# Prologue of a two-layer feature-interaction kernel: first-layer weights in four parts, and another order of the first tile

## What was changed

- The weights of layer 1 and their transposed copy are loaded, and summed, in four parts (chunks 0 to 3, 4 to 7, 8 to 11, 12 to 16), with tile 0's slots between them. `w1t` is staged in `hrep` instead of z. VectorE sums part 0 from SBUF; of parts 1 to 3 ScalarE first copies `w1t` into PSUM (`acc1`).
- In tile 0's layer 1 every chunk of VectorE is an instruction with its own signal; VectorE makes 4, 2, 2 and 3 chunks of units 0 to 3 and GpSimd 0, 2, 2 and 1. TensorE takes chunks of units 0 and 1 in turn, and sums in `acc2`.
- TensorE begins layer 1 of tile 1 (in `acc1`) without waiting for tile 0's relu; that wait stands ahead of layer 2.
- The relu and the stores of tile 0 come one unit earlier on ScalarE, its pooling after unit 3.
- On the queues: bias, wfc and bfc go out from ScalarE; tile 1's slot 4 goes ahead of its slots 0 to 3; of `w2` the first 8 chunks are loaded where all 32 were, and the other 24 behind the load of `hrep`.

```diff
--- before.py
+++ after.py
@@ -65,6 +65,11 @@
 RING = 4
 OPERANDS = 3
 V_CHUNKS = (3, 2, 3, 3)
+
+FIRST_V = (4, 2, 2, 3)
+
+W2_FIRST = 2 * BLK
+W1_PARTS = [(0, 4), (4, 8), (8, 12), (12, 17)]
 DMA = 16
 
 
@@ -117,7 +122,7 @@
         out_s = sb("out_s", [HALVES, PAIRS * TILE_B])
 
 
-        w1t_s = z[:, RING - 1].rearrange("p c t -> p (c t)")[:, 0:(C1 + 1) * FEAT].rearrange(
+        w1t_s = hrep[:, 1].rearrange("p c t -> p (c t)")[:, 0:(C1 + 1) * FEAT].rearrange(
             "p (c o) -> p c o", o=FEAT)
 
         operand = [ctx.enter_context(nc.psum_tensor(f"operand{b}", [P, W], F32))
@@ -125,13 +130,17 @@
         acc1 = ctx.enter_context(nc.psum_tensor("acc1", [P, T], F32))
         acc2 = ctx.enter_context(nc.psum_tensor("acc2", [P, T], F32))
 
+
+        w1t_p = acc1[:, :].rearrange("p (c o) -> p c o", o=FEAT)
+
         h_dram = nc.dram_tensor("h_scratch", [2, HROWS, W], F32, kind="Internal").ap()
 
         weights_loaded = sem("weights_loaded")
-        w1_loaded = sem("w1_loaded")
+        w1_loaded = [sem(f"w1_loaded{i}") for i in range(BLK)]
+        w1t_copied = sem("w1t_copied")
         w1_summed = sem("w1_summed")
         w2_loaded = sem("w2_loaded")
-        w1_rest_loaded = sem("w1_rest_loaded")
+        w2_rest_loaded = sem("w2_rest_loaded")
 
         x_first = [sem(f"x_first{a}") for a in range(BLK)]
         xa_loaded = [sem(f"xa_loaded{i}") for i in range(2)]
@@ -231,28 +240,36 @@
                     sp.dma_start(dst[0:FEAT], xg[0:FEAT, :]).then_inc(diag_loaded, DMA)
                     sp.dma_start(dst[FEAT:DIAG], xg[odd:FEAT:2, :]).then_inc(diag_loaded, DMA)
 
+            def load_w1(part):
+                lo, hi = W1_PARTS[part]
+                sp.dma_start(w1s[:, lo:hi, :], w1[:, lo:hi, :]).then_inc(w1_loaded[part], DMA)
+                sp.dma_start(w1t_s[:, lo:hi, :], w1t[:, lo:hi, :]).then_inc(w1_loaded[part], DMA)
+
 
             load_slot(0, 0, BLK)
             load_slot(0, 0, 0)
-            sp.dma_start(w1s[:, 0:BLK, :], w1[:, 0:BLK, :]).then_inc(w1_loaded, DMA)
-            sp.dma_start(w1t_s[:, 0:BLK, :], w1t[:, 0:BLK, :]).then_inc(w1_loaded, DMA)
-            for slot in range(1, BLK):
-                load_slot(0, 0, slot)
+            load_w1(0)
+            load_slot(0, 0, 1)
             load_slot(0, 0, BLK + 1)
-            sp.dma_start(w1s[:, BLK:, :], w1[:, BLK:, :]).then_inc(w1_rest_loaded, DMA)
-            sp.dma_start(w1t_s[:, BLK:, :], w1t[:, BLK:, :]).then_inc(w1_rest_loaded, DMA)
-            for slot in range(BLK + 2, SLOTS):
-                load_slot(0, 0, slot)
+            load_w1(1)
+            load_slot(0, 0, 2)
+            load_slot(0, 0, 3)
+            load_slot(0, 0, BLK + 2)
+            load_w1(2)
+            load_slot(0, 0, BLK + 3)
+            load_w1(3)
             load_diag(0)
-            sp.dma_start(bias_s[:, :], bias).then_inc(weights_loaded, DMA)
-            sp.dma_start(wfc_s[:, :, :], wfc).then_inc(weights_loaded, DMA)
-            sp.dma_start(bfc_s[:, :], bfc).then_inc(weights_loaded, DMA)
-            for slot in range(SLOTS):
+            load_slot(1, 1, BLK)
+            for slot in range(BLK):
                 load_slot(1, 1, slot)
-            sp.dma_start(w2s[:, :, :], w2).then_inc(w2_loaded, DMA)
+            for slot in range(BLK + 1, SLOTS):
+                load_slot(1, 1, slot)
+            sp.dma_start(w2s[:, 0:W2_FIRST, :], w2[:, 0:W2_FIRST, :]).then_inc(w2_loaded, DMA)
             sp.wait_ge(zd_ready, 1)
             load_diag(1)
             load_h(0, 0, STORE_DMAS * DMA, None)
+            sp.dma_start(w2s[:, W2_FIRST:, :], w2[:, W2_FIRST:, :]).then_inc(w2_rest_loaded, DMA)
+
             def step(s, parity, half):
                 if is_last(s):
                     return
@@ -295,13 +312,16 @@
                                           accum_out=pooled[:, layer, g, b:b + 1])
                 last.then_inc(done, 1)
 
-            def layer1_end(g, parity, half):
+            def layer1_relu(g, parity, half):
 
                 act.wait_ge(zd_used, g + 1)
                 if not (fixed(g) and g == 0):
                     act.wait_ge(h1_stored, g * (STORE_DMAS * DMA))
                     act.wait_ge(h1_pooled, g)
-                act.activation(h1[:, :], acc1[:, :], ACT.Relu, bias=bias_s[:, 0:1]
+                else:
+                    act.wait_ge(weights_loaded, W_DMAS * DMA)
+                acc = acc2 if fixed(g) and g == 0 else acc1
+                act.activation(h1[:, :], acc[:, :], ACT.Relu, bias=bias_s[:, 0:1]
                                ).then_inc(h1_ready, 1)
                 act.wait_ge(h1_ready, g + 1)
 
@@ -314,7 +334,6 @@
                     act.dma_start(h_dram[parity, FEAT:HROWS, cols],
                                   h1[h * FEAT + BLK:h * FEAT + BLK + KS * BLK, :]
                                   ).then_inc(h1_stored, DMA)
-                pool_rows(0, g, h1, h1_pooled)
 
             def layer2_end(g, s):
 
@@ -326,10 +345,19 @@
                                           accum_out=pooled[:, 1, g, b:b + 1])
                 last.then_inc(h2_ready, 1)
 
+            act.dma_start(bias_s[:, :], bias).then_inc(weights_loaded, DMA)
+            act.dma_start(wfc_s[:, :, :], wfc).then_inc(weights_loaded, DMA)
+            act.dma_start(bfc_s[:, :], bfc).then_inc(weights_loaded, DMA)
             for b in range(BLK):
                 act.wait_ge(xb_loaded[0][b], SLOT_DMAS * DMA)
                 fill(-1, b, BLK + b, 0)
-            act.wait_ge(weights_loaded, W_DMAS * DMA)
+                if b > 0:
+
+                    lo, hi = W1_PARTS[b]
+                    act.wait_ge(w1_loaded[b], 2 * DMA)
+
+                    act.wait_ge(w1_summed, b)
+                    act.copy(w1t_p[:, 0:hi - lo, :], w1t_s[:, lo:hi, :]).then_inc(w1t_copied, 1)
 
             def step(s, parity, half):
                 last = is_last(s)
@@ -338,8 +366,10 @@
                         act.wait_ge(xb_loaded[1 - parity][i],
                                     (half + 1 + (1 if parity else 0)) * (SLOT_DMAS * DMA))
                         fill(s, i, BLK + i, 1 - parity)
-                        if fixed(s) and s == 0 and i == BLK - 2:
-                            layer1_end(0, 0, 0)
+                        if fixed(s) and s == 0 and i == 1:
+                            layer1_relu(0, 0, 0)
+                        if fixed(s) and s == 0 and i == BLK - 1:
+                            pool_rows(0, 0, h1, h1_pooled)
                         continue
                     if i == ONE and fixed(s) and s == 0:
                         for a in range(BLK):
@@ -351,7 +381,8 @@
                     if i == ONE + 1 and not (fixed(s) and s == 0):
                         layer2_end(s - 1, s)
                     if i == ONE + BLK and not last:
-                        layer1_end(s + 1, 1 - parity, half + (1 if parity else 0))
+                        layer1_relu(s + 1, 1 - parity, half + (1 if parity else 0))
+                        pool_rows(0, s + 1, h1, h1_pooled)
 
             run(act, step)
             act.wait_ge(z_used, number(PAIRS - 1, UNITS - 1) + 1)
@@ -366,6 +397,10 @@
         def chunks(i):
 
             return V_CHUNKS[i % BLK]
+
+        def first_chunks(i):
+
+            return range(BLK - FIRST_V[1], BLK) if i == 1 else range(FIRST_V[i])
 
         def vectors(s, i, parity, lo, hi):
 
@@ -385,23 +420,38 @@
                                   operand[buffer][:, :].unsqueeze(1).broadcast_to((P, many, W)),
                                   ALU.mult).then_inc(zv_ready, 1)
 
-
-            dve.wait_ge(w1_loaded, 2 * DMA)
-            dve.tensor_tensor(w1s[:, 0:BLK, :], w1s[:, 0:BLK, :], w1t_s[:, 0:BLK, :], ALU.add
-                              ).then_inc(w1_summed, 1)
+            def sum_w1(part):
+                lo, hi = W1_PARTS[part]
+                if part == 0:
+                    dve.wait_ge(w1_loaded[0], 2 * DMA)
+                    other = w1t_s[:, lo:hi, :]
+                else:
+                    dve.wait_ge(w1t_copied, part)
+                    other = w1t_p[:, 0:hi - lo, :]
+                dve.tensor_tensor(w1s[:, lo:hi, :], w1s[:, lo:hi, :], other, ALU.add
+                                  ).then_inc(w1_summed, 1)
+
+            def first_make(i, a):
+
+                chunks_here = first_chunks(i)
+                dve.tensor_tensor(z[:, i, a, :], xs[:, 0, a, :], operand[at(-1, i)[1]][:, :],
+                                  ALU.mult
+                                  ).then_inc(zv_ready if a == chunks_here[-1] else zv_first, 1)
+
+
+            sum_w1(0)
             dve.wait_ge(operand_ready, 1)
-            many = chunks(0)
-            for a in range(many):
+            for a in first_chunks(0):
                 dve.wait_ge(x_first[a], SLOT_DMAS * DMA)
-                dve.tensor_tensor(z[:, 0, a, :], xs[:, 0, a, :], operand[0][:, :], ALU.mult
-                                  ).then_inc(zv_ready if a == many - 1 else zv_first, 1)
-            dve.wait_ge(w1_rest_loaded, 2 * DMA)
```

(92 more changed lines are left out.)

## What the kernel has to compute

```python
def reference(r_x, W1, b1, W2, b2, Wfc, bfc):      # r_x 512 x 64 x 64, all float32
    x0, h, xs = r_x[:, :, None, :], r_x, []
    for W, b in ((W1, b1), (W2, b2)):               # W 64 x 4096
        z = (x0 * h[:, None, :, :]).reshape(512, 64 * 64, 64)
        h = relu(einsum('oc,bcd->bod', W, z) + b[None, :, None])
        xs.append(h)
    pooled = sum(concatenate(xs, axis=1), axis=2)
    return pooled @ Wfc.T + bfc
```

## Baseline

| what | before |
|---|---|
| time, median of 3 runs | 1387.57 us (1387.03 to 1389.08) |
| the profiled execution's own time | 1388.64 us |
| its span in the profile | 1386.8 us |
| TensorE (PE) busy | 1356.8 us, 98% |
| VectorE (DVE) busy | 1180.0 us, 85% |
| GpSimd (POOL) busy | 1189.4 us, 86% |
| ScalarE (ACT) busy | 546.8 us, 39% |
| mean granted TensorE clock | 0.993 |

### Profiler output for the unedited kernel

One profiled execution on the slowest core, in us unless ns is written; L12 is line 12 of the kernel. 1 busy time (PEld: TensorE's weight loads), 2 busy tenths in 40 slices (PEclk: granted clock), 3 DMA queues, 4 the chain that ended last, 5 costly groups with the idle time before them and its releaser, 6 DMA issues.

```text
span 1386.8 us, 18961 instructions
## 1 busy us (share of the span) xinstructions
PE 1356.8 (98%) x6276; PEld 484.4 (35%) x6276; DVE 1180.0 (85%) x389; ACT 546.8 (39%) x1427; POOL 1189.4 (86%) x420
## 2 busy tenths in 40 slices
PE   5799999999999999999999999999999999999998
PEld 1233333333333333333333333333333333333332
DVE  7588988888988889888889888888888888888875
ACT  2334344434344344344344444343443443443432
POOL 6588989888888889898889898988888888888983
PEclk9899999999999999999999999999999999999999
DMA  9656655655656666566566556566566555565520
GB/s 349 166 165 188 195 168 171 181 168 177 200 158 181 173 171 192 182 172 181 155 191 191 172 171 185 160 178 200 165 173 180 179 177 186 169 185 161 162 72 1
DMA packets 59269, 240.95 MB, mean 174 GB/s; under 512 B 9718, under 2 KB 9974, under 8 KB 55030
## 3 DMA queue, kind: packets, MB, share of 16 engines
q1 hardware_dynamic: 51446, 228.69, 55.8%
q10 hardware_dynamic: 7808, 12.07, 3.0%
HBM read 228.66 MB, written 12.06 MB: 174 GB/s over the span
## 4 chain that ended last, share of the span: by engine, by line
PE 96%; DMA 2%; DVE 1%; SPq 0%; ACT 0%; ACTq 0%; issue 0%
PE acc L477 96%; DMA hrep<-h_scratch 1%; DMA z<-w1t 1%; DVE z L384 0%; DVE w1s L399 0%; SPq L213 0%; ACT h L324 0%; DMA h_scratch<-h 0%; ACTq L312 0%; SPq L224 0%; PE acc L530 0%; ACTq L314 0%; DVE pooled L417 0%; ACT h L304 0%; ACT h L359 0%
## 5 line engine op out<-in xcount | busy, mean ns | idle before, releaser
L477 PE MATMUL acc<-z,w2s 128*64 128x512 f32 x4096 | 889.1, 594 | 10.4 <-DVE z L384 7.8
L384 DVE TENSOR_TENSOR z<-hrep,operand 128x3072 f32<-128x3072 f32 (+1 forms) x256 | 779.7, 3085 | 135.8 <-DMA hrep<-h_scratch 77.2
L428 POOL TENSOR_TENSOR z<-hrep,xs 128x1024 f32<-128x1024 f32 (+1 forms) x256 | 742.1, 2927 | 107.0 <-PE acc L477 61.8
L288 ACT COPY operand<-xs 128x1024 f32<-128x1024 f32 x384 | 386.2, 1014 | 656.7 <-DVE z L384 375.9
L477 PEld LDWEIGHTS acc<-z,w2s 128*64 128x64 f32 x4096 | 315.9, 137 | 578.2 <-issue 565.4
L477 PE MATMUL acc<-z,w1s 128*64 128x512 f32 x2048 | 450.0, 597 | 15.6 <-DVE z L396 8.0
L428 POOL TENSOR_TENSOR z<-xs 128x1024 f32<-128x1024 f32 (+1 forms) x128 | 372.7, 2933 | 73.9 <-PE acc L477 62.6
L384 DVE TENSOR_TENSOR z<-xs,operand 128x2048 f32<-128x2048 f32 (+1 forms) x127 | 391.4, 3085 | 47.0 <-ACT operand L288 36.9
L477 PEld LDWEIGHTS acc<-z,w1s 128*64 128x64 f32 x2048 | 158.4, 138 | 300.9 <-issue 291.8
L294 ACT ACTIVATE h<-h 128x64 f32<-128x64 f32 x256 | 61.7, 243 | 77.6 <-issue 77.6
L324 ACT ACTIVATE h<-acc,bias_s 128x64 f32<-128x64 f32 x248 | 73.9, 322 | 12.8 <-PE acc L477 12.8
(11 more groups left out here) (8 smaller groups left out, 3.5 us busy)
## 6 DMA issues: line engine op xcount, KB each, us to landing
xs<-xp SPq DMA_DIRECT2D x256, 512.0 KB, 3.3
hrep<-h_scratch SPq DMA_DIRECT2D x32, 1680.0 KB
diag<-x SPq DMA_DIRECT2D x64, 256.0 KB, 3.8
diag<-x SPq DMA_DIRECT2D x64, 128.0 KB, 3.6
h_scratch<-h ACTq DMA_DIRECT2D x64, 128.0 KB
hrep<-h_scratch SPq DMA_DIRECT2D x32, 240.0 KB
hrep<-h_scratch SPq DMA_DIRECT2D x32, 128.0 KB
h_scratch<-h ACTq DMA_DIRECT2D x64, 56.0 KB
```

The lines of the kernel that those rows point to most:

```text
L288: act.copy(operand[at(s, i)[1]][:, :], xs[:, x_parity, slot, :]).then_inc(operand_ready, 1)
L384: dve.tensor_tensor(z[:, place, 0:many, :], vectors(s, i, parity, 0, many), operand[buffer][:, :].unsqueeze(1).broadcast_to((P, many, W)), ...
L428: pool.tensor_tensor(z[:, place, lo:BLK, :], vectors(s, i, parity, lo, BLK), xs[:, x_parity, slot, :].unsqueeze(1).broadcast_to((P, BLK - ...
L477: mm = pe.matmul(acc[h * FEAT:(h + 1) * FEAT, :], weights[0:count], values[:, h * T:(h + 1) * T], start=first, stop=last)
```

## Timing with the edit

New time over old: 0.9975, so close to no change.

| | before | after |
|---|---|---|
| time, median of 8 runs each | 1387.42 us (1386.85 to 1389.08) | 1384.03 us (1383.44 to 1385.16) |
| ratio, 95% interval | | 0.9975 (0.9965 to 0.9986) |
| the profiled execution's own time, its span | 1388.64, 1386.8 us | 1383.44, 1381.6 us |
| PE, DVE, POOL, ACT busy | 1356.8, 1180.0, 1189.4, 546.8 us | 1355.9, 1176.4, 1186.9, 547.9 us |
| mean granted TensorE clock | 0.993 | 0.995 |

The kernel is 3.4 us faster by the medians. What follows compares stations within the two traces; their sum is that 5.2.

The account below looks back on a forecast made before the run. TensorE runs almost without a gap behind 57.72 us, so the gain is what layer 2 of tile 0 starts earlier, bounded by a chain up to there: 57.7 - 51 = 6.7 us, 1387.6 - 6.7 = 1380.9 us, range 1377.0 to 1385.0.

Parts of the forecast that it names:

- Layer 1 ends near 26 to 27, 7 to 8 us earlier: Tile 0's layer 1: VectorE and GpSimd both finish near 23, so its diagonal ends near 26 to 27, not 34.3.
- The 17 us at which the last operand was to land: Tile 0's layer 1: GpSimd has 5 chunks at 2.45 us, and its last operand lands near 17 us.
- The sum of 4.29 us as a cost of its size: Start-up chain before layer 1: the large sum of w1t's second part takes 4.29 us, which the change takes out.
- The relu and the stores follow: After tile 0's layer 1: stores take 1 to 2 us longer than their 5; h1 in DRAM at 33, not 40.2.
- w2's smaller piece ends the bulk 2 us sooner: Load queues: leaving 24 of 32 w2 chunks (0.79 MB) for later ends bulk loads about 2 us sooner.
- its 34 us: Load queues before the change: bulk loads at about 400 GB/s ran until about 34 us.
- hrep at its old 12.4 to 14 us, TensorE waiting again: Before layer 2 of tile 0: hrep lands at 46 to 47.5, not 54.2; TensorE waits, restarts slowly, starts near 51.
- All of it kept: From layer 2 of tile 0 to the end: the whole 6.7 us of earlier start comes off the time.
- The other side: Stores and hrep's load queue behind bulk, w2's rest competes: 1388 to 1390 us; chances 0.09 within 0.2%, 0.03 slower.

## Review

### Why the prediction came out as it did

**The outcome and its cause.** 1380.9 us was forecast, 1384.03 was measured (before 1387.42): a gain of 3.4 us, half of the 6.7 that the sum had. The gain comes in the main from the first-layer part of the change, which ended layer 1 of tile 0 at 27.2 instead of 34.3 us. With the queue orders, the two-piece w2 and the earlier relu alone, layer 1 still ended at 35.5, layer 2 started at 58.2 instead of 57.7, and the time ratio was 0.9990 (0.9981 to 0.9998), against 0.9975 (0.9965 to 0.9986) for all of it. Of the 7.1 us only 3.5 reached the point where h1 is in DRAM, because h1 goes out over DMA queues that are full at that moment, and because its relu started 2.7 us late. With 0.77 MB taken out of the loads ahead, and the relu in its earliest place, the stores were in at 32.9 us instead of 36.7, and the kernel took 1379.89 us, 0.9943 of before (0.9926 to 0.9959).

**Layer 1 ends near 26 to 27, 7 to 8 us earlier: right.** It ended at 27.2. TensorE worked at a granted clock of 1.00 all through layer 1, where it had stood 6.4 us and then run at 0.51 for 5 us. VectorE's last chunk ended at 23.0 and GpSimd's last at 21.4, for both of which 23 was forecast. The 17 us at which the last operand was to land is in none of the rows given with it; ScalarE copied that operand at 17.09 before and at 16.45 after. Which of the two, the four parts or the interleaved order, does more was not separated.

**The sum of 4.29 us as a cost of its size: wrong in mechanism, harmless in the number.** Cut to 64 columns it still took 3.55 us, until GpSimd's 4.50 us instruction was over, and before, 3.5 of its 4.35 us lie ahead of the end of such an instruction; with one operand in PSUM the full 832 columns took 1.02 us beside a working GpSimd. The Trainium skill, page "SBUF — State Buffer", section "Who interferes with whom", says that a VectorE instruction with two SBUF inputs contends with a GpSimd instruction that reads SBUF; the traces agree, with 0.42 us for 256 columns beside an idle GpSimd and 3.55 for 64 beside a busy one. But with the PSUM copies taken out of the changed kernel its layer 1 ended 0.4 us later and the time was the same, 1384.17 us (ratio 0.9976): TensorE was the slower of the two, and the relu waited for a slot's load anyway.

**"The relu and the stores follow": the step that failed.** The prediction set the relu right behind TensorE and gave the stores 1 to 2 us more than their 5, so that h1 would be in DRAM at 33. It was there at 36.7. With TensorE done at 27.2, two things stand behind the 3.7 us.
- The relu started at 29.89, 2.7 us after TensorE's end. ScalarE works in order, and the operand copy ahead of the relu waited until 28.94 for a slot of tile 1. Before, TensorE had been the later of the two (34.3), so this order was hidden. Moving the relu ahead of that copy started it at 27.05, but h1 was in DRAM at 35.5, 1.2 us sooner than 36.7; the ratio went to 0.9966 (0.9953 to 0.9979), which overlaps that of the changed kernel.
- The four stores took 6.1 us from the issue of the first to the landing of the last, where the kernel before, whose queues had run dry by 35 us, took 5.1. That is the 1 us that was allowed for, but only because the relu was late: with the relu moved forward they took 7.7 us, and with 0.77 MB of bulk away as well 5.2, as on empty queues. So the bulk is the larger part of the 3.7 us missed: the relu's place gave back 1.2 (36.7 to 35.5), the bulk 2.6 (35.5 to 32.9). The last store alone is no measure of this. It landed 4.4 us after its issue began, and 2.1 us in the kernel before, but there the issue of the third store had taken 1.57 us by itself, where it took 0.45 after; why, no run shows. The two rows of the kernel before:

```profile
35.08 0.51 ACTq L312 DMA_DIRECT2D h_scratch<-h  x1
...
36.48 1.57 ACTq L312 DMA_DIRECT2D h_scratch<-h  x1
```

The Trainium skill, page "DMA: Bandwidth & Descriptors", section "Issuing engines are not separate DMA queues", says that DMAs started from different engines run on the same 16 DMA engines and interleave. The traces agree: ScalarE's stores took 7.7 us beside SyncE's loads and 5.2 with 0.77 MB less of them.

**"w2's smaller piece ends the bulk 2 us sooner": wrong.** The bulk was to end at about 32 us. In the changed kernel its last loads came in just before 35 us, as in the kernel before, and the stores were behind them. The DMA view of the first 35 us shows it: before, after, and for the kernel before with the queue orders, the two-piece w2 and the earlier relu alone.

```profile
DMA packets 3826, 12.13 MB, mean 346 GB/s; under 512 B 755, under 2 KB 1011, under 8 KB 3698
```

```profile
DMA packets 4456, 11.44 MB, mean 327 GB/s; under 512 B 824, under 2 KB 1848, under 8 KB 4456
```

```profile
DMA packets 3828, 11.34 MB, mean 324 GB/s; under 512 B 756, under 2 KB 1012, under 8 KB 3828
```

After, 0.79 MB less of bulk had moved (0.10 of the 11.44 MB are stores), but at 327 instead of 346 GB/s. Its packets are more and smaller, as most of the weights of layer 1 come in pieces of 128 KB instead of 416. Small pieces are not needed for the lower rate: the third kernel has the large pieces, and its 11.34 MB had also moved only by 34.5 us. The forecast took its 34 us from one trace, and that trace was a quick one: by 35 us it had moved 12.13 MB, where two more kernels with the same loads had moved 11.81 and 11.73. Why the rate differs stays open. That the two-piece w2 helps was tried: with w2 loaded whole, the last of the bulk came in about a microsecond later, 1.4 us more went by between relu and DRAM, and the kernel took 1386.0 us, 0.9985 of before (0.9976 to 0.9994). Layer 2 started only 0.4 us later, and the interval overlaps that of the changed kernel, so the time alone does not show it.

**hrep at its old 12.4 to 14 us, TensorE waiting again: right.** The last piece of the chain took 11.81 us (12.38 before), 13.5 us from h1 in DRAM to hrep landed (14.0 before), and TensorE stood 5.1 us ahead of layer 2, where it had stood 7.8. It stood less than forecast because it was done with layer 1 of tile 1 at 48.5 and not at 44: it had waited 3.88 us for slots ahead of it, and then worked 5 us at a clock of 0.50. This cost nothing, as hrep came later still.

**"All of it kept": right, within what can be told.** Layer 2 started 4.1 us sooner in the profiled execution and the span was 5.2 us shorter; the medians are 3.4 us apart. The 1.1 us between the two spans beyond the start fit the restart (an estimate: 1.9 us less at half the clock is worth about 0.95): after the shorter wait TensorE worked at about half its clock for 3.4 us (53.6 to 57.0), before for some 5.3 (57.7 to 63.0). Windows of 3 us, before and then after, show it: the third figure from the end is the granted clock, behind it the DMA share and GB/s.

```profile
60.00:63.00 3.00, 3.00 (x10) 0.92 (x8) 3.00 (x2) 1.44 (x2) 3.00 (x2) 0.51 0.41 102
```

```profile
57.00:60.00 3.00, 3.00 (x16) 1.08 (x14) 3.00 (x2) 0.74 (x4) 3.00 (x3) 1.00 0.57 171
```

**The other side** (the stores and the load of hrep queue behind the bulk, w2's rest competes, hrep lands where it did or later) did not come about. The first of these, the stores behind the bulk, is what took most of the missing gain; its weight should have been put into the sum. The load of hrep was not slowed against before, and w2's rest behind it cost little: 11.81 us with it, 11.48 with w2 loaded whole ahead.

### What to carry to other kernels

When a stage ends earlier, follow its result through every engine and queue that it meets at the new time: an engine that works in order may stand at something that had long been there before, and queues that had run dry may still be full. Seven us off the first stage gave 3.4; 0.77 MB of loads out of the way of 0.38 MB of stores, with the relu in its earliest place, gave about 4 us more. Time a group of stores from its first issue to its last landing, as the last one alone leaves out what the issues before it took. Before a slow sum between engines is shrunk, look at what the other engine runs at its end.

### What the runs showed of the hardware

- VectorE's add with both operands in SBUF stood until the running GpSimd instruction ended: 0.42 us for 256 columns with GpSimd idle, 3.55 for 64 columns (until 0.08 us behind GpSimd's end) and 4.35 for 832 (until 0.9 us behind it) with it busy. The trace has the wait as busy time of the add. With one operand in PSUM, 832 columns took 1.02 us.
- The wait goes both ways: in the changed kernel with all sums from SBUF, the add that began at 21.71 us took its 0.48 us, and GpSimd's diagonal product, begun at the same time, took 2.71 us where it takes 2.37.
- Four stores of 0.38 MB together took 4.9 and 5.1 us from the first issue to the last landing in two kernels whose queues had run dry, 5.7 to 7.7 us with the bulk loads of another queue under way, and 5.2 with 0.77 MB less of these.
- The same list of loads had moved 12.13, 11.81 and 11.73 MB by 35 us in three traces.
